# One body of a staged vision block on five engines, its instruction order rewritten on four of them

**Profiler page.** The page is one execution under the profiler, slowest core; times in us unless marked ns, Lnnn a source line. Parts: engine busy times, 40 slices in busy tenths (PEclk is TensorE's granted clock), DMA queues, the critical chain, the costliest instruction groups (busy, mean ns, idle before and its releaser), DMA issues.

```text
span 556.4 us, 13603 instructions
## 1 busy us (share of the span) xinstructions
PE 468.4 (84%) x4464; PEld 404.8 (73%) x4464; DVE 372.9 (67%) x1061; ACT 253.1 (45%) x575; POOL 295.1 (53%) x340
## 2 busy tenths in 40 slices
PE   2697998797997997998988876798995999889972
PEld 2495886675875876867867655787994999888871
DVE  2626568778578778777777967647862556777874
ACT  1433534434533525334344331553563677667651
POOL 0324324247657568378378572261675667556560
PEclk9989897997997996996997955787999999999995
DMA  9483316117227145255145153462427667888654
GB/s 314 140 259 96 120 40 189 31 58 220 75 74 228 61 115 185 64 148 154 51 152 187 57 154 92 130 196 81 145 93 223 209 190 230 290 277 270 183 146 146
DMA packets 57843, 84.50 MB, mean 152 GB/s; under 512 B 8299, under 2 KB 47087, under 8 KB 57648
## 3 DMA queue, kind: packets, MB, share of 16 engines
q1 hardware_dynamic: 47840, 62.69, 38.0%
q0 software_dynamic: 8368, 20.03, 10.1%
q10 hardware_dynamic: 1568, 0.91, 0.5%
HBM read 43.92 MB, written 41.64 MB: 154 GB/s over the span
## 4 chain that ended last, share of the span: by engine, by line
PE 55%; DVE 22%; issue 10%; ACT 5%; DMA 4%; POOL 4%; SPq 1%; DVEq 0%; ACTq 0%; POOLq 0%
PE mid L1318 12%; PE mid L1301 6%; PE mid L1302 6%; PE mid L1303 6%; PE ps_s L1301 4%; PE ps_s L1303 3%; PE ps_s L1302 3%; PE ps_pt L1547 3%; PE ps_pt L1386 2%; PE ps_s L1375 2%; PE ps_o L1400 2%; DVE fr L1207 2%; PE mid L1325 2%; POOL expert_pages L550 2%; DMA arena<-in_xT_dram 2%
## 5 line engine op out<-in xcount | busy, mean ns | idle before, releaser
L600 POOL DMA_INDIRECT expert_rows<-arena x89 | 88.5, 995 | 64.2 <-ACT arena L814 46.3
L550 POOL DMA_INDIRECT expert_pages<-arena,dest x96 | 94.1, 980 | 41.1 <-issue 24.8
L515 POOL TENSOR_TENSOR arena<-arena,rinv 101x592 f32<-101x592 f32 x32 | 38.8, 1212 | 89.9 <-DVE rinv L919 89.8
L1318 PE MATMUL mid<-wp_s,arena 128*128 128x256 f32 (+1 forms) x288 | 69.7, 394 | 10.2 <-DMA arena<-in_xT_dram 10.2
L1301 PE MATMUL ps_s<-wexp_h,fr 128*128 (+1 forms) x216 | 65.9, 305 | 5.7 <-DVE fr L1207 5.0
L1318 PEld LDWEIGHTS mid<-wp_s,arena 128*128 128x128 f32 (+1 forms) x288 | 47.7, 172 | 25.9 <-issue 12.4
L1303 PE MATMUL ps_s<-wexp_h,fr 128*128 (+1 forms) x216 | 62.6, 290 | 0.0
L1302 PE MATMUL ps_s<-wexp_l,fr 128*128 (+1 forms) x216 | 62.5, 290 | 0.0
L652 ACT ACTIVATE arena<-arena 101x592 f32<-101x592 f32 x32 | 22.7, 710 | 82.8 <-DVE arena L911 82.8
L1301 PE MATMUL mid<-w_h,fr 128*37 128x256 f32 (+2 forms) x176 | 51.6, 293 | 3.0 <-DVE fr L925 2.6
L1213 DVE TENSOR_TENSOR arena<-arena,ps_s 128x256 f32<-128x256 f32 x54 | 22.6, 418 | 46.4 <-ACT arena L796 45.2
(11 more groups left out here) (176 smaller groups left out, 1217.1 us busy)
## 6 DMA issues: line engine op xcount, KB each, us to landing
arena<-expert_pages SPq DMA_DIRECT2D x89, 136.0 KB, 2.7
arena<-expert_rows SPq DMA_DIRECT2D x18, 512.0 KB, 4.6
expert_pages<-zero_s SPq DMA_DIRECT2D x6, 1224.0 KB, 9.2
arena<-in_wexp_dram SPq DMA_DIRECT2D x17, 384.0 KB, 3.2
arena<-in_xT_dram SPq DMA_DIRECT2D x7, 888.0 KB, 6.0
arena<-normed_rows SPq DMA_DIRECT2D x18, 128.0 KB, 2.9
out_dram<-arena SPq DMA_DIRECT2D x18, 128.0 KB
residual_rows<-arena SPq DMA_DIRECT2D x16, 128.0 KB, 1.8
```

The source lines that it names most:

```text
L515: pool.tensor_tensor(probs(u), probs(u), rinv[0:SPAN, u % 2, :, None].to_broadcast([SPAN, HEADS, N]), ALU.mult).then_inc(S["s_norm"], 1)
L550: pool.indirect_dma_start(out=pages, out_offset=bass.IndirectOffsetOnAxis(ap=dest[0:ROWS[t], i % 2, t, k:k + 1], axis=0), in_=xrow[0:ROWS[ ...
L600: pool.indirect_dma_start(out=yk, out_offset=bass.IndirectOffsetOnAxis(ap=homes_i[:, q:q + 1], axis=0), in_=ystage[:, q % YRING], in_offse ...
L1318: m = pe.matmul(bank("patch", i, t)[0:ROWS[t], 0:D], x_s[:, c, tile(t)], wp_s[:, c], start=(c == 0), stop=(c == PC - 1))
```

**Starting point.**

| what | before |
|---|---|
| median of 3 runs | 558.54 us |
| profiled execution, its time | 558.27 us |
| profiled execution, its span | 556.4 us |
| PE matmul busy | 468.4 us (84%) |
| DVE busy | 372.9 us (67%) |
| POOL busy | 295.1 us (53%) |
| ACT busy | 253.1 us (45%) |
| POOL scatters to the pages (L550), 96 | 980 ns each |
| chain that ended last | PE 55%, DVE 22%, issue 10%, ACT 5%, DMA 4%, POOL 4% |

**Task.**

```python
h = patches(x) @ W.T + b + pos_embd                      # (64, 36, 256)
h = concatenate([cls_tok, h], axis=1)                    # (64, 37, 256)
n = layernorm(h)
q, k, v = heads(n @ Wq) * s, heads(n @ Wk) * s, heads(n @ Wv)
attn = softmax(where(causal, q @ k.T, -inf))
h = h + merge(attn @ v) @ Wo
n = layernorm(h)
scores = sigmoid(n @ gate_w.T)
keep = best 2 of 4 groups of (scores + gate_bias);  idx = top 4 experts inside them
y = sum over idx of scores[idx] * ((silu(n @ w1.T) * (n @ w3.T)) @ w2.T)
z = (silu(n @ ws1.T) * (n @ ws3.T)) @ ws2.T
out = h + y + z
```

**Change tried.** The order of the calls inside the steady `body` is rewritten on PE, DVE, ACT and Pool, for the bodies -1 to 6; `last_body` and the expert stage keep their order. On Pool the scatters, which stood in four groups of three, stand singly, in twos, threes and fours, and `heads_apart` of the pairs 1 to 3 comes ahead of the first `normalize`. The turning for the second norm (`turn2`) is called by tile, so that PE can put something between the tiles, and the computation of the places (`places`) is split in `pages_needed` and the rest. The order of the PSUM banks follows PE's.

```diff
--- before
+++ after
@@ -248,9 +248,9 @@
             turns += [("patch", a, t) for t in range(TILES) if front_on]
             turns += [("turn2", c, n) for n in range(2) if back_on] + [("lg", c, 0)] * back_on
             turns += [("full", c, 0), ("order", c, 0)] * (b == ITERS - 1)
-            turns += [("turn1", a, n) for n in range(2) if front_on] + [("qk", a, n) for n in range(4) if front_on]
-            turns += [("v", a, n) for n in range(2) if front_on] + [("rank", c, 0)] * back_on
-            turns += [("v", a, n) for n in range(2, 4) if front_on]
+            turns += [("turn1", a, n) for n in range(2) if front_on] + [("qk", a, n) for n in range(2) if front_on]
+            turns += [("v", a, 0)] * front_on + [("qk", a, n) for n in range(2, 4) if front_on]
+            turns += [("rank", c, 0)] * back_on + [("v", a, n) for n in range(1, 4) if front_on]
         last = [None, None, None]
         for n, use in enumerate(turns):
             name, i, t = use
@@ -539,52 +539,71 @@
                 pool.iota(meta(i, 3), [[TOPK * P, TILES], [1, TOPK]], base=TOPK * TOK * i - BIG,
                           channel_multiplier=TOPK, allow_small_or_imprecise_dtypes=True).then_inc(S["home_ok"], 1)
-            def to_pages(i, k):
-
-                if k == 0:
+            def to_pages(i, *parts):
+
+                if parts[0] == 0:
                     pool.wait_ge(S["home_ok"], i + 1)
                     pool.wait_ge(S["x2_ok"], TILES * (i + 1))
                     pool.wait_ge(S["route"], ROUTE_STEPS * (i + 1))
                     pool.wait_ge(S["pages_in"], 16 * CLEARS[i])
-                for t in range(TILES):
+                for n in parts:
+                    k, t = divmod(n, TILES)
                     pool.indirect_dma_start(
                         out=pages, out_offset=bass.IndirectOffsetOnAxis(ap=dest[0:ROWS[t], i % 2, t, k:k + 1], axis=0),
                         in_=xrow[0:ROWS[t], i % 2, t], in_offset=None).then_inc(S[f"sc_out{i % 2}"], 16)
             def body(b):
                 a, c = b + 1, b - 1
-                for p in range(PAIRS):
-                    if b >= 0 and p + 1 < PAIRS:
-                        heads_apart(b, p + 1)
-                    if b >= 0:
-                        normalize(b, p)
-                    if p == 0 and c >= 0:
-                        norm(c, 1, "h2", "x2_ok")
-                        result_places(c)
-                    if p == 1 and a < ITERS:
-                        norm(a, 0, "h", "xn_ok")
-                    if p == 3 and a < ITERS:
-                        heads_apart(a, 0)
-                    if c >= 1:
-                        to_pages(c - 1, p)
-                    if p == 2 and 2 * b + 3 < NE:
-                        split_experts(range(2 * b + 2, 2 * b + 4))
+                A, Q, C = a < ITERS, b >= 0, c >= 0
+                if Q:
+                    heads_apart(b, 1)
+                    heads_apart(b, 2)
+                if c >= 1:
+                    to_pages(c - 1, 0, 1)
+                if Q:
+                    heads_apart(b, 3)
+                if c >= 1:
+                    to_pages(c - 1, 2)
+                if C:
+                    norm(c, 1, "h2", "x2_ok")
+                    result_places(c)
+                if c >= 1:
+                    to_pages(c - 1, 3)
+                if Q:
+                    normalize(b, 0)
+                    normalize(b, 1)
+                if A:
+                    norm(a, 0, "h", "xn_ok")
+                if 2 * b + 3 < NE:
+                    split_experts(range(2 * b + 2, 2 * b + 4))
+                if c >= 1:
+                    to_pages(c - 1, 4, 5, 6, 7)
+                if Q:
+                    normalize(b, 2)
+                if c >= 1:
+                    to_pages(c - 1, 8)
+                if Q:
+                    normalize(b, 3)
+                if A:
+                    heads_apart(a, 0)
+                if c >= 1:
+                    to_pages(c - 1, 9, 10, 11)
             def last_body():
                 b, c = ITERS - 1, ITERS - 2
                 heads_apart(b, 1)
-                to_pages(c - 1, 0)
+                to_pages(c - 1, 0, 1, 2)
                 normalize(b, 0)
                 heads_apart(b, 2)
                 heads_apart(b, 3)
                 normalize(b, 1)
                 norm(c, 1, "h2", "x2_ok")
                 result_places(c)
-                to_pages(c - 1, 1)
+                to_pages(c - 1, 3, 4, 5)
                 normalize(b, 2)
-                to_pages(c - 1, 2)
+                to_pages(c - 1, 6, 7, 8)
                 normalize(b, 3)
-                to_pages(c - 1, 3)
+                to_pages(c - 1, 9, 10, 11)
             split_weight(2)
             split_weight(3)
...
@@ -705,52 +723,60 @@
             def body(b):
                 a, c, u = b + 1, b - 1, PAIRS * b
                 A, Q, C = a < ITERS, b >= 0, c >= 0
+                first, second = 2 * b + 2, 2 * b + 3
+                if first < NE:
+                    split_expert(first)
                 if Q:
                     exponentials(u)
+                    exponentials(u + 1)
                 if C:
-                    for t in range(TILES):
-                        norm2(c, t)
-                if Q:
-                    exponentials(u + 1)
-                    probabilities(u)
+                    norm2(c, 0)
+                    norm2(c, 1)
+                if second < NE:
+                    split_expert(second)
                 if C:
+                    norm2(c, 2)
                     turned2(c, 0)
                     turned2(c, 1)
                 if Q:
-                    attended(u)
-                    exponentials(u + 2)
+                    probabilities(u)
+                if A:
+                    norm1(a, 0)
                 if C:
                     gate(c)
                 if A:
-                    for t in range(TILES):
-                        norm1(a, t)
-                if Q:
+                    norm1(a, 1)
+                    norm1(a, 2)
+                if Q:
+                    attended(u)
                     probabilities(u + 1)
                 if A:
                     turned1(a, 0)
                     turned1(a, 1)
-                split_experts(range(2 * b + 2, min(2 * b + 4, NE)))
-                if Q:
-                    attended(u + 1)
-                    exponentials(u + 3)
+                if Q:
+                    exponentials(u + 2)
                 if A:
                     queries_keys(a, 0)
                     queries_keys(a, 1)
                 if Q:
+                    exponentials(u + 3)
+                if A:
+                    queries_keys(a, 2)
+                    values(a, 0)
+                if Q:
+                    attended(u + 1)
+                if A:
+                    queries_keys(a, 3)
+                if Q:
                     probabilities(u + 2)
-                if A:
-                    queries_keys(a, 2)
-                    queries_keys(a, 3)
-                    values(a, 0)
+                    attended(u + 2)
+                if A:
                     values(a, 1)
                 if Q:
-                    attended(u + 2)
                     probabilities(u + 3)
+                    attended(u + 3)
                 if A:
                     values(a, 2)
-                if Q:
-                    attended(u + 3)
-                if A:
                     values(a, 3)
             def last_body():
...
@@ -985,8 +1011,7 @@
                 dve.tensor_reduce(meta(i, 1), prod[:], AX.X, ALU.add)
                 dve.tensor_scalar(meta(i, 2), topi[:, :, 0:TOPK], 1.0, None, ALU.add).then_inc(S["route"], 1)
-            def places(i):
-
+            def pages_needed(i):
                 r, now, then = ROUTE_STEPS * i, i % 2, (i + 1) % 2
                 dve.wait_ge(S["rank_ps"], i + 1)
@@ -1010,6 +1035,12 @@
                 dve.tensor_tensor(square[:], below_b[:], more[:, None, :].to_broadcast([P, E, E]),
                                   ALU.mult).then_inc(S["route"], 1)
                 dve.tensor_copy(paged[:, then], number[:, 1])
+
+            def places(i):
+
+
+                r, now, then = ROUTE_STEPS * i, i % 2, (i + 1) % 2
+                per_tile = [P, TILES, E]
                 dve.wait_ge(S["route"], r + 21)
                 dve.tensor_reduce(first[:], square[:], AX.X, ALU.add).then_inc(S["route"], 1)
                 dve.wait_ge(S["route"], r + 22)
@@ -1047,50 +1078,45 @@
                 a, c, u = b + 1, b - 1, PAIRS * b
                 A, Q, C = a < ITERS, b >= 0, c >= 0
                 if Q:
+                    heads_apart(b, 1)
                     off_max(u)
                 if C:
-                    residual(c, 0)
-                if Q:
-                    heads_apart(b, 1)
-                if C:
-                    residual(c, 1)
-                if Q:
+                    for t in range(TILES):
+                        residual(c, t)
```

(142 more changed lines are left out.)

**Forecast.** TensorE was taken to set the pace in the steady bodies; regaining 4.5 of 7.2 us lost in each of seven gives 31 us, 558.5 - 31 = 527.5. Predicted 528 us, range 514 to 547.

**Outcome.** New time over old: 0.9535, so faster.

The changed kernel took 534.12 us (median of 4 runs, 530.18 to 542.73) against 558.75 us before (4 runs); the ratio is 0.9535, with an interval of 0.950 to 0.957, so about 26 us less. A second set of four runs, on another occasion, gave 536.32 us and 0.9569 (0.951 to 0.963).

A forecast was written before the change was run, and what follows sets the result against it.

The forecast's parts named there:

- PE sets the pace and loses its time to waits inside a body: Steady bodies: TensorE is busy 35.87 of 39.68 us, most of any engine; what a body loses lies in one place.
- the first wait: In a steady body, PE waits 2.14 us before the fourth pair's scores, for Pool's `heads_apart` behind three scatters.
- The slow clock goes with the hole: After the hole PE runs 4.90 us at clock 0.50, costing 2.4 us; about 1.3 more inside it; goes with the waits.
- the hole: Between 207.22 and 215.38 in one body, PE is busy for only 4.69 of 8.16 us: 3.5 us idle.
- the 7.2 us that it saw lost in a body: Loss per steady body: 3.5 us idle, 2.4 us of slow clock after the hole, about 1.3 us inside it.
- No wait over 1 us, a body of about 33 us: Walking the four engines' new lists by the old durations finds no wait over 1 us, a body of about 33 us.
- late links of a VectorE that is nearly full: In the new body VectorE would be 30 of 33 us busy, so each late link shows on PE.
- 4.5 us for each of seven bodies, 31 us: Bodies 0 to 6 each regain 4.5 of the 7.2 us lost: 7 x 4.5 = 31 us.
- The expert stage keeps its time: After the seven bodies, the expert stage and the last body keep their time.
- The prediction's way to a slower kernel: `normalize` of first two pairs behind four scatters and second norm on Pool: PE waits over 3 us; 564 us; slower 0.09.

**Why the prediction was right, and where its size was off.**

**PE sets the pace and loses its time to waits inside a body: right.** Before, PE was idle for 27.7 of 271.8 us in the seven bodies, and after the change for 13.4 of 250.3. With 7.2 us of shorter busy time for the same matmuls, that makes the 21.5 us that the bodies gave, of 21.9 in the span.

**The main cause: the scores of the fourth pair no longer wait for Pool's `heads_apart` behind three scatters, and the matmuls behind them no longer wait for ScalarE's evictions of q and k, which stood behind `exponentials(u + 3)`. The prediction named the first wait and did not see the second.** Putting Pool's instruction back behind three scatters in the changed kernel made PE wait 4.25 us for it and took the time to 552.2 us, some 16 us more than the changed kernel's 536. Moving it alone in the kernel before gave only 3.9 us (554.8 us): PE waited 1.2 or 2.2 us later in the body, for the q and k evictions that ScalarE had behind `exponentials`, which waited for VectorE's maximum, behind the routing. With the two evictions moved ahead on ScalarE as well, the kernel took 543.4 us, 15 us less than before. So the two moves together are 15 of the about 24 us, and Pool's move alone does not do it; the move on ScalarE was not run alone. The changed kernel also takes that maximum (`off_max(u + 3)`) ahead of the second part of the routing on VectorE, and what this gives by itself was not measured.

The second wait could be read before the change, in body 1, which has no scatters yet. There PE does not wait for `heads_apart` at all, but 3.20 us for the evictions (L637):

```profile
102.55 0.41 PE L1301 MATMUL mid<-fr,w_h 128*128 128x296 f32 x1 [3.20 <-ACT arena L637]
```

In the changed kernel this wait is gone, and body 1 gives 6.4 us (40.5 to 34.1), more than any other body. The prediction read one later body and took it for all seven.

**The other 9 us are not isolated.** They hold PE's own new order and the rest of the moves on VectorE, ScalarE and Pool. Against the kernel with those two moves, the changed kernel waits 0.46 in place of 1.33 us for the first norm in a late body, and in body 1 it no longer waits 2.3 us for the evictions: of the 11.4 us between the seven bodies of the two traces (261.7 and 250.3), 4.7 are in body 1. Embedding the three tiles in one stretch, the patches together on PE and `attended` behind them on VectorE, was added to the kernel with the two moves: the norm's wait was then 0.89 us, but the kernel took 549.2 us, with nothing gained in the late bodies.

**The slow clock goes with the hole: half right.** The prediction put the half clock down to the waits before the turning and before the scores of the fourth pair (the hole), priced it at 2.4 + 1.3 = 3.7 of the 7.2 us that it saw lost in a body, and took it as gone in most of its size. Two things came out otherwise. First, the price: the same body's work keeps PE busy for 32.97 us at a granted clock of 1.00 after the change, against 35.87 at 0.87 before, so the clock took about 2.9 us. Second, in the body that it read, the clock fell already in the wait of 1.33 us for the first norm (209.49 to 210.82), ahead of the 2.14 us wait (PE's busy time is the number behind the window's length, the granted clock the third from the end):

```profile
209.50:210.00 0.50, 0.00 (x0) 0.00 (x0) 0.14 (x1) 0.50 (x2) 0.41 (x2) 1.00 0.90 335
210.00:210.50 0.50, 0.00 (x0) 0.00 (x0) 0.34 (x2) 0.50 (x3) 0.31 (x2) 0.53 1.08 392
```

With the 2.14 us wait alone taken away, the granted clock of the bodies 2 to 6 was still 0.91 to 0.96, against 0.87 to 0.91. In the second trace of the changed kernel it is 1.00 in the bodies 1, 4 and 6, and 0.87, 0.91 and 0.95 in 2, 3 and 5; in its first trace it is 0.91 in four bodies that last 37.55 us with the same waits that at 1.00 give 35.04.

**No wait over 1 us, a body of about 33 us: wrong.** This was the step that failed in detail. A wait of 1.36 us for `attended` on VectorE remains, behind `groups_kept`, whose first instruction takes 1.07 us in place of 0.19. The full-speed body is 35.0 us, not 33. Taking that wait away (`attended` ahead of the routing) brought 1.71 us of waits for `normalize`, and the time stayed at 536.2 us. That late links of a VectorE that is nearly full (31.6 of 35.0 us) show on PE was foreseen, and the 1.36 us are such a link.

**4.5 us for each of seven bodies, 31 us: the term that was mis-sized.** Six bodies gave 239.2 - 215.7 = 23.5 us, 3.9 each in the mean. Body 0, counted with them, lost 2.0 us (34.6 for 32.6). It has no projection to fill the time between its first two scores, and PE waits 1.8 us for VectorE there; its wait for the first norm is 1.2 us shorter, so idle time is only 0.4 us more, and the other 1.6 us are longer busy time (31.0 for 29.5), at a granted clock of 0.90 in place of 0.95. Together the bodies gave 21.5 us in that trace, and the timed runs 22 to 26 us, in place of 31.

**The expert stage keeps its time: right,** 245.3 for 245.9 us in that trace (241.9 in the first trace). The prediction's way to a slower kernel, a wait of over 3 us for `normalize` behind four scatters and the second norm on Pool, did not come: PE waits 0.5 us for it in body 2 of the changed kernel's second trace and not at all in the other bodies.

**What to carry to other kernels.**

In kernels whose engines run fixed lists, a wait of the pacing engine is seldom the only one in its place: move its releaser ahead, and look in the same trace for what stood hidden behind it, down to the lists of the engines one step further back. A round of the loop that lacks the first wait can show the second one bare, as body 1 did here. One such move can be worth little (3.9 us here) and two together much (15 us with one more line), so they must be tried as sets. Check the first and last bodies on their own, where the filler work is missing, and count the clock: with the same gaps of about half a microsecond and 1.36 us, a body took 35.04 us where the clock stayed up and 37.55 where it fell.

**What the runs showed of the hardware.**

Bodies with the same order and the same waits ran at different clocks: after gaps of 0.45 and 1.35 us in 4 us, TensorE kept 2.4 GHz (1.00) in the body at 182.7 us and fell to 1.2 GHz (0.50) for about 3 us in the next one. In the body at 146.2 us it fell after a single gap of 0.44 us. Busy time by window, second trace (PE's busy time is the number behind the window's length, the granted clock the third from the end):

```profile
239.00:240.00 1.00, 0.32 (x24) 0.35 (x26) 0.95 (x3) 0.00 (x0) 0.69 (x2) 1.00 1.09 410
240.00:241.00 1.00, 1.00 (x28) 0.91 (x17) 0.97 (x4) 0.00 (x0) 0.72 (x1) 0.54 0.86 335
241.00:242.00 1.00, 1.00 (x6) 1.00 (x6) 1.00 (x2) 0.00 (x0) 0.96 (x1) 0.50 0.62 221
```

The Trainium skill, "TensorE: Matmul & The Clock Gate", section "What's actually happening", says that a monitor sets this clock by how busy the engine has lately been. The rows agree: the falls at 240.5 us here and at 210.2 us in the kernel before came behind and in a gap of PE. That equal gaps were followed by a fall in one body and not in another is what these traces show beside it.

A VectorE instruction on 128 x 48 elements (L957, the first of `groups_kept`) took 1.07 us where it ran beside a Pool instruction, and 0.18 where it did not. It starts at 200.88 and ends at 201.95, as Pool's split of the expert weights (L499, 200.10 + 1.81 = 201.91) ends; in all six bodies of this trace that have both, it ends 0.03 to 0.05 us behind Pool's. With `attended` ahead of it, it started after the split's end (200.87 + 1.81 = 202.68):

```profile
200.10 1.81 POOL L499 TENSOR_TENSOR wexp_l<-arena,wexp_h 128x768 fp32r<-128x768 f32 x1
```

```profile
200.87 1.81 POOL L499 TENSOR_TENSOR wexp_l<-arena,wexp_h 128x768 fp32r<-128x768 f32 x1
...
204.60 0.18 DVE L957 TENSOR_SCALAR lg<-lg 128x48 f32<-128x48 f32 x1
```

The Trainium skill, "SBUF — State Buffer", section "SBUF: two separate sides", says that GpSimd and some VectorE instructions (those in a mode that uses two ports, and those with two inputs in SBUF beside a GpSimd instruction that reads SBUF) take one shared pair of ports as an exclusive lock, and that the one that comes second blocks. The times of this instruction agree; in which mode it ran no trace here shows. VectorE's busy time in the seven bodies rose from 198.6 to 207.6 us. Of these 9.0 us, 4.9 are this instruction's six executions (6.4 us in place of 1.5), so a new order also moves such meetings; the cause of the rest is not shown.
